# Grouped attention: one of the eight products with values moves from GpSimd to VectorE

### Which function is being tuned?

```python
x = x + _L1_attn_ref(_layernorm(x, axis=-1), L1_attn_w_qkvw, L1_attn_w_out)

# H = 16 heads, G = 4, HD = DIM // H // G = 4 columns per head
qkvw = x @ w_qkvw
...
q, k, v = (shp(q), shp(k), shp(v))     # B*G, H, S, HD after a reshape that mixes rows and columns
...
scores = q @ k.swapaxes(-2, -1) * scale
attn = jax.nn.softmax(scores, axis=-1)
o = (attn @ v).swapaxes(1, 2).reshape(B, S, dim)
return o * w.reshape(B, S, dim) @ w_out
```

### What does the change do?

GpSimd no longer makes the product of unit 7; it makes seven per group (`PV_P`). VectorE makes the product of unit 7 of the last group, after `total4(n - 1, 3)` and ahead of `keys(n, 4)`, and writes it to a slot of its own ring, `prodD`. So `RING_D` has five uses per group in place of four, and `RING_P` eleven in place of twelve. The readers of that product wait for a new semaphore, `s4_v7`. The instruction is the same, with the same operands apart from the output buffer.

```diff
--- before.py
+++ after.py
@@ -30,10 +30,11 @@
 I4, R4 = 16, 64
 GROUPS = 2 * G4
 
-RING_D = (("q", 2, 0), ("q", 4, 0), ("q", 6, 0), ("q", 0, -1))
-RING_P = (("v", 6, 1), ("q", 3, 0), ("v", 7, 1), ("v", 0, 0), ("v", 1, 0), ("v", 2, 0), ("q", 5, 0), ("v", 3, 0),
+RING_D = (("q", 2, 0), ("v", 7, 1), ("q", 4, 0), ("q", 6, 0), ("q", 0, -1))
+RING_P = (("v", 6, 1), ("q", 3, 0), ("v", 0, 0), ("v", 1, 0), ("v", 2, 0), ("q", 5, 0), ("v", 3, 0),
           ("v", 4, 0), ("q", 7, 0), ("v", 5, 0), ("q", 1, -1))
 QK_D, QK_P = (0, 2, 4, 6), (1, 3, 5, 7)
+PV_P = 7
 SLOTS4 = 3
 FF = 704
 QB = 16
@@ -248,8 +249,8 @@
          s4_sub, s4_e, s4_sum, s4_rcp) = (sem(f"s4_{x}") for x in (
              "x2", "st", "mv", "ve", "rs", "h", "hps", "hT", "w", "wq", "qD", "qP", "s", "max", "sub", "e",
              "sum", "rcp"))
-        s4_v, s4_o, s4_on, s4_ow, s4_ops, s4_oT, s4_y, s4_x = (
-            sem(f"s4_{x}") for x in ("v", "o", "on", "ow", "ops", "oT", "y", "x"))
+        s4_v7, s4_v, s4_o, s4_on, s4_ow, s4_ops, s4_oT, s4_y, s4_x = (
+            sem(f"s4_{x}") for x in ("v7", "v", "o", "on", "ow", "ops", "oT", "y", "x"))
         w5_back, w5_out, s5_ws = sem("w5_back"), sem("w5_out"), sem("s5_ws")
         (s5_w, s5_wps, s5_wT, s5_wq, s5_st, s5_mv, s5_ve, s5_rs, s5_h, s5_xmx, s5_xsc, s5_xn, s5_xp, s5_xr,
          s5_xq) = (sem(f"s5_{x}") for x in (
@@ -281,6 +282,17 @@
             if u in QK_D:
                 return prodD[slot4(RING_D, "q", n, u)], (s4_qD, len(QK_D) * n + (QK_D.index(u) + 1))
             return prodP[slot4(RING_P, "q", n, u)], (s4_qP, len(QK_P) * n + (QK_P.index(u) + 1))
+
+        def valued4(n, u):
+
+            return (s4_v, PV_P * n + (u + 1)) if u < PV_P else (s4_v7, n + 1)
+
+        def products_v4(slot, n, u):
+
+            ps = sc4[:, 2 * u:2 * u + 2].rearrange("p i c j -> p (i c j)")
+            out = slot.rearrange("p i x j -> p (i x j)")
+            return (out.rearrange("p (d x) -> p d x", d=D4), ps.unsqueeze(1).broadcast_to([P, D4, 2 * C4 * I4]),
+                    QK[n % H4][:, 2].unsqueeze(2).broadcast_to([P, D4 * C4 * I4, 2]), ALU.mult)
 
         def even_q4(n):
             return bank[2 + n % 2].rearrange("p (u i e) -> p u i e", u=4, i=2)
@@ -1374,7 +1386,7 @@
                     return
                 dve.wait_ge(s4_max, 8 * n + (u + 1))
                 if n > 0:
-                    dve.wait_ge(s4_v, 8 * (n - 1) + (u + 1))
+                    dve.wait_ge(*valued4(n - 1, u))
                     dve.wait_ge(s4_sum, 4 * (n - 1) + (u // 2 + 1))
                 dve.tensor_tensor(pairs4(u), bank[u % 2][:].rearrange("p (i c j) -> p i c j", i=2, j=I4),
                                   mx4[:, 2 * u:2 * u + 2].unsqueeze(3).broadcast_to([P, 2, C4, I4]),
@@ -1384,12 +1396,23 @@
 
                 if not 0 <= n < GROUPS:
                     return
-                dve.wait_ge(s4_v, 8 * n + (u + 1))
+                dve.wait_ge(*valued4(n, u))
                 if n >= 2:
                     dve.wait_ge(s4_ow, 2 * (n - 1))
-                src = prodP[slot4(RING_P, "v", n, u)].rearrange("p i x j -> p (i x j)")
+                slot = prodP[slot4(RING_P, "v", n, u)] if u < PV_P else prodD[slot4(RING_D, "v", n, u)]
+                src = slot.rearrange("p i x j -> p (i x j)")
                 dve.tensor_reduce(o4[:, n % 2, (2 * u) % 8:(2 * u) % 8 + 2, u // 4],
                                   src.rearrange("p (x j i) -> p i x j", j=I4, i=2), AX_X, ALU.add).then_inc(s4_o, 1)
+
+            def products(n, u):
+
+                if not 0 <= n < GROUPS:
+                    return
+                use = used4(RING_D, "v", n, u)
+                if use is not None:
+                    dve.wait_ge(*use)
+                dve.wait_ge(s4_e, 8 * n + (u + 1))
+                dve.tensor_tensor(*products_v4(prodD[slot4(RING_D, "v", n, u)], n, u)).then_inc(s4_v7, 1)
 
             def total4(n, z):
 
@@ -1456,6 +1479,7 @@
                 max4(n, 1)
                 sub4(n, 1)
                 total4(n - 1, 3)
+                products(n - 1, 7)
                 keys(n, 4)
                 max4(n, 2)
                 sub4(n, 2)
@@ -1741,17 +1765,11 @@
                 if use is not None:
                     pool.wait_ge(*use)
                 pool.wait_ge(s4_e, 8 * n + (u + 1))
-                ps = sc4[:, 2 * u:2 * u + 2].rearrange("p i c j -> p (i c j)")
-                out = prodP[slot4(RING_P, "v", n, u)].rearrange("p i x j -> p (i x j)")
-                pool.tensor_tensor(out.rearrange("p (d x) -> p d x", d=D4),
-                                   ps.unsqueeze(1).broadcast_to([P, D4, 2 * C4 * I4]),
-                                   QK[n % H4][:, 2].unsqueeze(2).broadcast_to([P, D4 * C4 * I4, 2]),
-                                   ALU.mult).then_inc(s4_v, 1)
+                pool.tensor_tensor(*products_v4(prodP[slot4(RING_P, "v", n, u)], n, u)).then_inc(s4_v, 1)
 
             def s4(n):
                 products(n - 1, 6)
                 keys(n, 3)
-                products(n - 1, 7)
                 products(n, 0)
                 products(n, 1)
                 products(n, 2)
```

### What did one profiled run look like?

One profiled execution on the slowest core, in us unless ns is written; L12 is line 12 of the kernel. 1 busy time (PEld: TensorE's weight loads), 2 busy tenths in 40 slices (PEclk: granted clock), 3 DMA queues, 4 the chain that ended last, 5 costly groups with the idle time before them and its releaser, 6 DMA issues.

```text
span 2446.7 us, 36316 instructions
## 1 busy us (share of the span) xinstructions
PE 2316.4 (95%) x10980; PEld 1467.7 (60%) x10980; DVE 1715.0 (70%) x3193; ACT 1032.7 (42%) x2701; POOL 1580.2 (65%) x1351
## 2 busy tenths in 40 slices
PE   7999899999988999899999988999999999689998
PEld 3555466666665555466666664555655655356665
DVE  4888577777753332477777763664599999878886
ACT  4765466666651111366666651111422332222332
POOL 4775688888860112588788761222599999756774
PEclk9999899999999999899999999999999999989999
DMA  4100000000002110100000001110000000000000
GB/s 150 44 0 9 12 11 9 9 11 9 2 14 78 30 30 20 51 11 10 9 10 10 2 10 48 28 31 17 1 1 1 1 1 38 1 1 18 17 17 18
DMA packets 53243, 47.95 MB, mean 20 GB/s; under 512 B 5864, under 2 KB 50608, under 8 KB 52400
## 3 DMA queue, kind: packets, MB, share of 16 engines
q1 hardware_dynamic: 53168, 47.03, 6.1%
HBM read 23.64 MB, written 6.55 MB: 12 GB/s over the span
## 4 chain that ended last, share of the span: by engine, by line
PE 38%; issue 25%; POOL 22%; DVE 10%; DMA 3%; ACT 1%; POOLq 1%; SPq 0%; DVEq 0%; ACTq 0%
PE bank L599 11%; PE bank L609 7%; POOL arena L1645 5%; POOL arena L1663 4%; POOL arena L1657 4%; PE bank L673 4%; POOL arena L1787 3%; PE bank L448 3%; DVE arena L1391 3%; PE bank L480 2%; PE bank L529 2%; PE bank L658 1%; DMA arena<-F 1%; POOL arena L1790 1%; DMA X<-in_x 1%
## 5 line engine op out<-in xcount | busy, mean ns | idle before, releaser
L529 PE MATMUL bank<-arena 128*128 128x512 f32 x768 | 371.1, 608 | 9.2 <-DVE arena L1205 8.3
L1645 POOL TENSOR_TENSOR arena<-arena 128x512 f32<-128x512 f32 x256 | 266.2, 1041 | 169.2 <-DVE arena L1179 169.2
L599 PE MATMUL bank<-arena 128*128 128x512 f32 (+1 forms) x704 | 317.0, 595 | 1.0 <-DVE F L1217 1.0
L884 ACT ACTIVATE arena<-arena 128x256 f32<-128x256 f32 x512 | 256.0, 502 | 71.3 <-DVE arena L1174 69.1
L947 ACT ACTIVATE arena<-bank,arena 128x512 f32<-128x512 f32 x96 | 65.9, 686 | 412.2 <-PE bank L599 412.2
L599 PEld LDWEIGHTS bank<-arena 128*128 128x128 f32 (+1 forms) x704 | 131.6, 189 | 141.0 <-issue 135.3
L1312 DVE SCALAR_TENSOR_TENSOR arena<-bank,arena 128x512 f32<-128x512 f32 x96 | 71.5, 747 | 201.2 <-ACT arena L947 201.2
L529 PEld LDWEIGHTS bank<-arena 128*128 128x128 f32 x768 | 139.5, 195 | 115.7 <-issue 110.1
L1168 DVE TENSOR_TENSOR arena<-bank,arena 128x512 f32<-128x512 f32 x256 | 175.1, 684 | 46.1 <-PE bank L499 46.1
L1746 POOL TENSOR_TENSOR arena<-arena,F 128x2048 f32<-128x2048 f32 x48 | 195.4, 4085 | 14.4 <-PE bank L673 13.2
L609 PE MATMUL bank<-arena 128*128 128x256 f32 (+1 forms) x768 | 185.5, 386 | 16.4 <-DVE arena L1312 16.4
(11 more groups left out here) (182 smaller groups left out, 4903.3 us busy)
## 6 DMA issues: line engine op xcount, KB each, us to landing
X<-in_x SPq DMA_DIRECT2D x8, 512.0 KB, 3.9
arena<-F SPq DMA_DIRECT2D x64, 64.0 KB
arena<-F SPq DMA_DIRECT2D x16, 256.0 KB
out<-X SPq DMA_DIRECT2D x8, 512.0 KB, 2.9
arena<-F SPq DMA_DIRECT2D x64, 63.5 KB
arena<-F SPq DMA_DIRECT2D x16, 254.0 KB
arena<-in_wqkv SPq DMA_DIRECT2D x2, 1536.0 KB, 7.0
arena<-in_w SPq DMA_DIRECT2D x2, 1386.0 KB, 6.3
```

Of the source, the lines that this page charges most:

```text
L529: mm = pe.matmul(dst, s2_hT[:, k], wqkv[:, k, lo:lo + 512], start=k == 0, stop=k == KD - 1)
L599: mm = pe.matmul(bank[b + 2 * (j % 2)][0:n, :], w1[:, k, c:c + n], s3_hT[:, k], start=k == 0, stop=k == KD - 1)
L884: i = act.activation(pr[:, p, h], pr[:, p, h], ACT.Exp, bias=nmx[:, p, h:h + 1], accum_out=sm[:, p, h:h + 1])
L1645: pool.tensor_tensor(pr[:, p], pr[:, p], rsm[:, p].unsqueeze(2).broadcast_to([P, 2, 2 * P]), ALU.mult).then_inc(s2_nm, 1)
```

### How fast was the old version?

| what | value |
|---|---|
| median of 3 runs | 2447.89 us (2446.62 to 2448.38) |
| the profiled execution | 2448.74 us, span in the trace 2446.7 us |
| busy, share of the span | PE 95%, DVE 70%, ACT 42%, POOL 65% |
| one group of the fourth stage | 48.2 us (the first of VectorE's two residual additions begins at 1857.67 and again at 1905.87) |
| products with values, L1746 | 64 instructions on GpSimd, 1747.7 to 2132.8 us |

### Did it help?

New time over old: 1.007, so slower.

The changed kernel takes 2464.51 us (2463.54 to 2465.5, 4 runs), the kernel before 2447.68 us beside it. The ratio is 1.007, 95% interval 1.0058 to 1.0082. The forecast was 2453 us, range 2449 to 2459: the side was right, and the measured rise of 16.8 us is about three times the forecast one of about 5 us. The profiled execution took 2463.6 us, with a span of 2461.8 us.

The account below looks back on a forecast made before the run. The prediction took VectorE's order to set the group period, lengthened from 48.2 to about 48.9 us. Seven groups at 0.7 us gave +4.8, with the stage's end about +5 in all: 2453 us, range 2449 to 2459.

Parts of the forecast that it names:

- VectorE becomes the bound, GpSimd's freed 4 us come to nothing: Grouped attention loop: TensorE and GpSimd hang on VectorE's delay; GpSimd's gained 4 us go to waiting for ring slots.
- The product costs 2.28 us, 2.3 from SBUF alone: New VectorE product per group: 2.28 us with one PSUM source, about 2.3 extended from 704 SBUF-only columns at 0.88.
- The idle 1.5 us ahead of the maximum absorb part of it, 0.7 us per group are left: VectorE's wait before each group's score maximum: product fills it; 2.28 less 0.1 overlap less 1.52 leaves some 0.7 us.
- Seven groups at 0.7 us, and the two ends of the stage, some 0.2 us together: Whole stage: seven groups give +4.8 us; its end comes about 0.7 us later, the last group giving some back.
- The sum: Whole kernel: the groups' +4.8 us and the stage's end make about +5 us in all, 2453 us.
- The other side, GpSimd's 4.09 us freeing the period: Group loop: GpSimd sets the period, freeing 0.7 us per group, about 2443 us; chance of over 0.2% faster 0.08.
- the likeliest case: Whole kernel: slower by over 0.2%, chance 0.50; in the groups GpSimd waits for ring slots that VectorE's reductions free.

### Why the prediction had the right side and a third of the size

**The main cause.** About 10 of the 16.8 us are waits of VectorE inside its own new product: with both operands in SBUF it doesn't run while a GpSimd product runs. In six of the eight groups it comes up 1.7 us before the end of one and takes 3.85 us in place of 2.28, and VectorE has no slack after it. With one operand read from PSUM, and all else the same, the kernel took 2454.4 us and not 2464.5. With the product one place later in VectorE's order, where a GpSimd product has just begun, the product took 5.69 us and the kernel 2477.8; with the GpSimd product that it meets cut into four instructions, the product took 3.15 us and the kernel 2459.0. The other 7 us are the work itself, for which VectorE has too little room.

Point by point:

- *VectorE becomes the bound, GpSimd's freed 4 us come to nothing.* Right. VectorE went from 48.17 to 49.73 us busy in 50, GpSimd from 48.73 to 44.66, and GpSimd waits 30.0 us in the stage for VectorE's reductions, which free its ring slots (19.8 and 10.2 us in the two rows of its products). In a group that is 1.6 us ahead of its fourth product and 3.3 ahead of its fifth, as forecast. The side followed from this.
- *The product costs 2.28 us, 2.3 from SBUF alone.* This is the step that failed. In the changed kernel the product took 3.85 us, 1.57 of them waiting. The forecast carried the duration over from an instruction with one source in PSUM, and from an SBUF-only one in the last stage (L1518, 0.88 us for 704 columns; in proportion to the columns that would be 2.57 us for 2048, so the 2.3 of the forecast takes part of the 0.88 as fixed). That one was no fair witness: in the stretch read of that stage (2250 to 2270 us of the kernel before) only GpSimd instructions of one column ran beside it. The 2.28 us themselves were right for a product that meets no GpSimd work: the last one of the stage took just that. In the seven others it was 2.79 us once and 3.85 us six times.
- *The idle 1.5 us ahead of the maximum absorb part of it, 0.7 us per group are left.* Right by mechanism, and near in size: with the PSUM operand the group grew from 48.21 to 48.80 us, 0.59 us. In the changed kernel the wait is gone (the maximum at 1899.50 starts without one), and 2.15 us per group are left: 0.59 for the work and 1.56 for the wait in the product.
- *Seven groups at 0.7 us, and the two ends of the stage, some 0.2 us together.* Only five periods grew by the 0.59 us, 3.0 us in all, and the ends cost far more. VectorE takes one reciprocal per group, which marks the groups. From its first product of the stage to the first reciprocal the kernel with one operand from PSUM is 2.2 us longer than the kernel before: there VectorE had no wait behind the new product's place (the first one of 1.52 us ends at 1846.23), and the product cost its whole length. From the sixth reciprocal to the end of the stage it is 2.2 us longer again, nearly all of it between the last two (35.5 us against 33.3), where the forecast had 0.7 us less what the last group gives back. Together that is 7.4 us in its trace, where 5 were forecast. Too much for the groups and too little for the ends cancel in part: that the 2453 us lie so near the 2454.4 of the kernel without the wait is in part luck.
- *The sum.* The stage is 17.05 us longer in the trace: 401.63 us before (1739.45 to 2141.08) and 418.68 us after (1737.48 to 2156.16). The stage began 2.0 us earlier in the later trace, so the whole spans differ by only 15.1 us. The same stretch with one operand from PSUM is 409.00 us. So 7.4 us are work and order, and 9.7 us the waits inside VectorE's product: 5 times 1.56, 0.5 at the first product and 1.4 at the end.
- *The other side, GpSimd's 4.09 us freeing the period.* It didn't come: GpSimd waits for VectorE in each group, as the forecast of the likeliest case had it.

The kernel before holds a sign that the forecast read past. The even units' queries are copied to PSUM as well (`even_q4`), though `QK` in SBUF holds them; VectorE's four key products per group read that copy beside a GpSimd that is 97% busy, and take 2.28 us. Whether the copy was made to avoid this wait isn't shown. Of VectorE's 128x2048 instructions none had two SBUF sources; the change brought in the first.

### What carries over to other kernels?

Before an elementwise operation with two tensors moves from GpSimd to VectorE, look where its sources lie and what GpSimd will be running at that moment. With both sources in SBUF, add to its duration the rest of the GpSimd instruction that it will meet: it was 0.5 to 3.4 us here, beside GpSimd products of 4.1 us that read SBUF. A source in PSUM took the wait away, and a GpSimd instruction cut into quarters brought it down to 0.87 us. The place sets its size: one place later it grew from 1.57 to 3.41 us, and the last product of the stage, with no GpSimd product beside it, had none. A place inside the group where it is none wasn't looked for. Take the duration of a moved operation from a row that has the same kinds of sources and the same neighbour: a duration well above the least of its line, with no wait shown ahead of it, was the mark of this wait here.

### What did the runs show of the hardware?

- The wait is not shown as idle time. Both engines count it as busy and name no releaser; GpSimd's held product reads 6.16 us in place of 4.09, and VectorE's product, issued just behind the start of a GpSimd product, reads 5.69 in place of 2.28.
- Which engine waits is set by who comes first, and it goes by instruction: a GpSimd product that is running keeps its 4.10 us, the next one waits for VectorE's product to end (2.07 us), and a product cut in four gives way after a quarter (VectorE waits 0.87 us and not 1.57).
- VectorE's reductions of 128x2048 with their single source in SBUF are untouched beside GpSimd: 2279 ns before, 2277 after. So are its products with one source in PSUM: 2278 ns before, 2279 after.
